# One ring of 27 fields stored in growing DMAs, multiplies that read PSUM, and a new batch order

## The chip, the cores and the metric

The kernel runs on one core of one Trainium2 chip. The metric is device time in microseconds (us), as the median of timed runs. One further execution was recorded by the hardware profiler; its records are the profile and the trace that are quoted here.

## The reference

The input `r_inputs` is a float32 array of 512 rows (the batch), 50 fields and 32 elements per field. `L0_rec_bilinear_kernel` holds one 32x32 matrix for each field.

```python
x = jnp.reshape(inputs, (-1, 50, 32))
proj = jnp.einsum('bfe,feg->bfg', x, bilinear_kernel)
out = proj[:, :, None, :] * x[:, None, :, :]
return out.reshape(B, 50 * 50, 32)
```

Each field of each row is projected by its own matrix, and each projected field is multiplied, element by element, with all 50 fields of the same row. For one batch row and one projected field this gives 50 x 32 = 1600 numbers, 6400 bytes. The whole output is 512 x 2500 x 32 float32, 163.84 MB, against 3.3 MB of `x` and 0.2 MB of weights. The arithmetic is exact float32 throughout.

## The kernel before

The batch is cut into 4 tiles of 128 rows, one row on each SBUF partition (`x_rows`, L35: row = tile x 128 + partition). Each tile has 50 fields. Two fields make a pair; five pairs make a block. So there are 20 blocks of 10 fields, and 100 pairs.

TensorE (`tensor`, L209) transposes each field of `x` from 128x32 to 32x128 through an identity matrix (L213) and multiplies it with its 32x32 weights into `proj_ps` (L222). ScalarE (L174) sits between: it copies the block of `x` to a fixed place, `x_block` (L197), copies the transposed block out of PSUM to `xT` (L185), and copies the finished projection out of PSUM to `proj_sb` in SBUF (L188). `proj_sb` holds the projections of all four tiles, so TensorE and ScalarE run ahead of everything else and are never held back by what follows.

VectorE (L135) does the multiplies. One instruction (`multiply`, L138 to 146) forms a pair: 2 projected fields times 50 fields, 3200 elements on each of 128 partitions, into one of five buffers `ring0` to `ring4` of 12,800 bytes per partition. The very first pair is made in two halves.

SyncE (L95) issues all loads of `x` and then one store DMA for each pair (L107, L114, L116, L119): 99 DMAs of 128 pieces of 12,800 bytes and two of 128 pieces of 6,400 bytes. The 128 pieces lie 320,000 bytes apart in the output. A buffer of the ring is filled again when its store has landed (`stored[s]`, L163), so at most five stores are outstanding. Loads of `x`: five pairs of tile 0, the rest of tile 0, then the three other tiles (L98 to 100). The weights are loaded from ScalarE's queue (L178, L179).

The work is in loops (`tiles_and_blocks`, L84): a first block written out, a loop over blocks 1 to 4 of tile 0, and a nested loop over the tiles 1 to 3.

Of the kernel before, what the change touches and what calls it, by code (L numbers as in the profile page):

```python
# [4 lines left out]
P = 128  # L17


def field_products_kernel(nc: bass.Bass, x: bass.AP, w: bass.AP, out: bass.AP):  # L20
    fp32 = mybir.dt.float32
    ALU = mybir.AluOpType

    B, F, E = x.shape
    TILES = B // P
    ROW = F * E
    PAIRS = F // 2
    K = 2 * E
    RING = 5
    BLOCKS = PAIRS // RING  # L30
    BCOLS = RING * K
    PIECE = 2 * ROW
    assert TILES * P == B and PAIRS * 2 == F and BLOCKS * RING == PAIRS

    x_rows = x.rearrange("(t p) f e -> p t (f e)", p=P)  # L35
    w_rows = w.rearrange("f e g -> e f g")
    out_rows = out.rearrange("(t p) (c q) e -> t p c (q e)", p=P, c=PAIRS)

    with ExitStack() as ctx:
        def sb(name, shape):  # L40
            return ctx.enter_context(nc.sbuf_tensor(name, shape, fp32))
# [6 lines left out]

        x_sb = sb("x_sb", [P, TILES * ROW])
        proj_sb = sb("proj_sb", [P, TILES * ROW])  # L50
        w_sb = sb("w_sb", [E, ROW])
        ident = sb("ident", [P, P])
        x_block = sb("x_block", [P, BCOLS])
        xT = sb("xT", [E, 2 * RING * P])
        ring = [sb(f"ring{s}", [P, PIECE]) for s in range(RING)]

        xT_ps = ps("xT_ps", [E, 3 * 512])
        proj_ps = ps("proj_ps", [P, 512])
# [8 lines left out]
        block_copied = sem("block_copied")  # L67
# [3 lines left out]
        proj_ready = sem("proj_ready")  # L71
        filled = sem("filled")
        half_filled = sem("half_filled")
        half_stored = sem("half_stored")
        stored = [sem(f"stored{s}") for s in range(RING)]

        FIRST_LOTS = [(0, 1), (1, RING)]
        FIRST_AT = [0, 512]  # L80

        def tiles_and_blocks(eng, first, block):  # L84

            first()
            with eng.Fori(1, BLOCKS) as k:
                block(0, k, k)
            with eng.Fori(1, TILES) as t:
                with eng.Fori(0, BLOCKS) as k:  # L90
                    block(t, k, t * BLOCKS + k)

        with nc.Block() as block:

            @block.sync  # L95
            def _(sp):

                sp.dma_start(x_sb[:, 0:BCOLS], x_rows[:, 0, 0:BCOLS]).then_inc(x_head_loaded, 16)  # L98
                sp.dma_start(x_sb[:, BCOLS:ROW], x_rows[:, 0, BCOLS:ROW]).then_inc(x_tile_loaded, 16)
                sp.dma_start(x_sb[:, ROW:TILES * ROW].rearrange("p (t c) -> p t c", c=ROW),  # L100
                             x_rows[:, 1:TILES, :]).then_inc(x_loaded, 16)

                def store(t, k, u):
                    for s in range(RING):

                        sp.wait_ge(filled, u * RING + s + 1)
                        sp.dma_start(out_rows[bass.ds(t, 1), :, bass.ds(k * RING + s, 1), :],  # L107
                                     ring[s][:, :]).then_inc(stored[s], 16)

                def first():  # L110

                    half = PIECE // 2
                    sp.wait_ge(half_filled, 1)
                    sp.dma_start(out_rows[0, :, 0, 0:half], ring[0][:, 0:half]).then_inc(half_stored, 16)  # L114
                    sp.wait_ge(filled, 1)
                    sp.dma_start(out_rows[0, :, 0, half:PIECE], ring[0][:, half:PIECE]).then_inc(stored[0], 16)  # L116
                    for s in range(1, RING):
                        sp.wait_ge(filled, s + 1)
                        sp.dma_start(out_rows[0, :, s, :], ring[s][:, :]).then_inc(stored[s], 16)  # L119

                tiles_and_blocks(sp, first, store)

                sp.wait_ge(half_stored, 16)
                for s in range(RING):
                    sp.wait_ge(stored[s], 16 * TILES * BLOCKS)

            @block.gpsimd
            def _(pool):

                nc.gpsimd.memset(ident[:, :], 0.0).then_inc(ident_zero, 1)  # L130
                pool.wait_ge(ident_zero, 1)
                nc.gpsimd.affine_select(out=ident[:, :], in_=ident[:, :], compare_op=ALU.not_equal, fill=1.0,  # L132
                                        base=0, pattern=[[-1, P]], channel_multiplier=1).then_inc(ident_ready, 1)

            @block.vector  # L135
            def _(dve):

                def multiply(x_col, proj_col, buffer, fields):  # L138

                    return nc.vector.tensor_tensor(  # L140
                        out=buffer.rearrange("p (i j e) -> p i j e", i=fields, e=E),
                        in0=x_sb[:, bass.ds(x_col, ROW)].rearrange("p (a j e) -> p a j e", a=1, e=E)
                        .to_broadcast([P, fields, F, E]),
                        in1=proj_sb[:, bass.ds(proj_col, fields * E)].rearrange("p (i a g) -> p i a g", a=1, g=E)
                        .to_broadcast([P, fields, F, E]),
                        op=ALU.mult)

                def first():
                    half = PIECE // 2
                    dve.wait_ge(x_head_loaded, 16)  # L150
                    dve.wait_ge(x_tile_loaded, 16)
                    dve.wait_ge(proj_ready, 1)
                    multiply(0, 0, ring[0][:, 0:half], 1).then_inc(half_filled, 1)
                    multiply(0, E, ring[0][:, half:PIECE], 1).then_inc(filled, 1)
                    dve.wait_ge(proj_ready, 2)
                    for s in range(1, RING):
                        multiply(0, s * K, ring[s][:, :], 2).then_inc(filled, 1)
                    dve.wait_ge(half_stored, 16)

                def products(t, k, u):  # L160
                    dve.wait_ge(proj_ready, u + 2)
                    for s in range(RING):
                        dve.wait_ge(stored[s], u * 16)  # L163
                        multiply(t * ROW, u * BCOLS + s * K, ring[s][:, :], 2).then_inc(filled, 1)

                first()
                with dve.Fori(1, BLOCKS) as k:  # L167
                    products(0, k, k)
                dve.wait_ge(x_loaded, 16)
                with dve.Fori(1, TILES) as t:  # L170
                    with dve.Fori(0, BLOCKS) as k:
                        products(t, k, t * BLOCKS + k)

            @block.scalar  # L174
            def _(act):

                w_fields = w_sb[:, :].rearrange("e (f g) -> e f g", g=E)
                act.dma_start(w_fields[:, 0:2 * RING, :], w_rows[:, 0:2 * RING, :]).then_inc(w_head_loaded, 16)  # L178
                act.dma_start(w_fields[:, 2 * RING:F, :], w_rows[:, 2 * RING:F, :]).then_inc(w_loaded, 16)  # L179

                def evacuate(lot, a, b, col, at=0):


                    act.wait_ge(transposed, lot + 1)
                    nc.scalar.copy(xT[:, 2 * a * P:2 * b * P],  # L185
                                   xT_ps[:, at:at + 2 * (b - a) * P]).then_inc(xT_ready, 1)
                    act.wait_ge(projected, lot + 1)
                    nc.scalar.copy(proj_sb[:, bass.ds(col, (b - a) * K)],  # L188
                                   proj_ps[:, a * K:b * K]).then_inc(proj_ready, 1)

                def first():
                    for lot, (a, b) in enumerate(FIRST_LOTS):
                        evacuate(lot, a, b, a * K, FIRST_AT[lot])

                def project(t, k, u):

                    nc.scalar.copy(x_block[:, :], x_sb[:, bass.ds(u * BCOLS, BCOLS)]).then_inc(block_copied, 1)  # L197
                    evacuate(u + 1, 0, RING, u * BCOLS)

                first()  # L200
                act.wait_ge(x_tile_loaded, 16)
                with act.Fori(1, BLOCKS) as k:
                    project(0, k, k)
                act.wait_ge(x_loaded, 16)
                with act.Fori(1, TILES) as t:
                    with act.Fori(0, BLOCKS) as k:
                        project(t, k, t * BLOCKS + k)

            @block.tensor  # L209
            def _(pe):  # L210
                def transpose(a, b, src, at=0):
                    for i, f in enumerate(range(2 * a, 2 * b)):
                        last = nc.tensor.transpose(xT_ps[:, at + i * P:at + (i + 1) * P],  # L213
                                                   src[:, f * E:(f + 1) * E], ident[:, :])
                    last.then_inc(transposed, 1)
# [51 lines left out]
```

## Time and profile before

| | |
|---|---|
| median of 3 runs | 401.52 us (401.43 to 401.59) |
| span of the profiled execution | 399.7 us |
| time around the span (median less span) | 1.8 us |
| VectorE busy | 347.6 us, 87% of the span |
| TensorE matmuls busy | 135.7 us, 34%, all in the first half |
| ScalarE busy | 42.6 us, 11% |
| HBM read / written | 3.48 MB / 163.84 MB |
| mean DMA rate over the span | 419 GB/s |

The profiled execution's own time is its span, from the first to the last instruction, and what lies around it. The span is cut into 40 slices of about 10 us in the page; the DMA rate stands at 294, 381 and 415 GB/s in the first three and between 418 and 430 in nearly all that follow, with 360 in the last.

### The profile page before, as it was taken

To read this page: it belongs to the slowest core of one execution; us is meant where nothing else is said; L and a number is where in the kernel's file an instruction comes from. 1 tells how busy PE (TensorE), PEld (TensorE's weight loads), DVE (VectorE), ACT (ScalarE), POOL (GpSimd) and SP (SyncE) were. 2 spreads that over 40 slices of the span, in tenths; PEclk is the share of its full clock that TensorE was granted. 3 is DMA by queue.
4 is the path that set the end of the run, shared out by engine and by line. 5 is a ranking of instruction groups with operands and counts; after the bars stand their busy time and mean duration, and the time that the engine had idled before them with its cause. 6 is when DMAs were issued, how large, how long until landed. Compare 5 with 4: busy or idle time off the path is not lost.

```text
span 399.7 us, 2441 instructions
## 1 busy us (share of the span) xinstructions
PE 135.7 (34%) x600; PEld 113.3 (28%) x600; DVE 347.6 (87%) x101; ACT 42.6 (11%) x62; POOL 0.7 (0%) x6
## 2 busy tenths in 40 slices
PE   5776777766777777766000000000000000000000
PEld 4665566555666666655000000000000000000000
DVE  2899999999989889898998999989899999899930
ACT  2122222222222222222000000000000000000000
POOL 0000000000000000000000000000000000000000
DMA  8999999999999999999999999999999999999998
GB/s 294 381 415 427 429 420 418 430 428 423 420 430 425 420 425 427 424 420 429 428 421 421 430 424 425 423 430 421 425 425 427 423 421 430 423 428 421 430 421 360
DMA packets 16865, 167.34 MB, mean 419 GB/s; under 512 B 3296, under 2 KB 3424, under 8 KB 4192
## 3 DMA queue, kind: packets, MB, share of 16 engines
q1 hardware_dynamic: 15232, 167.12, 99.4%
q10 hardware_dynamic: 1632, 0.20, 0.3%
q8 instruction: 1, 0.02, 0.0%
HBM read 3.48 MB, written 163.84 MB: 419 GB/s over the span
## 4 chain that ended last, share of the span: by engine, by line
DMA 62%; DVE 25%; issue 6%; PE 2%; SPq 0%; DVEq 0%; ACT 0%
DMA out_dram<-ring 61%; DVE ring L140 25%; PE proj_ps L222 1%; DMA x_sb<-in_r_inputs_dram 1%; PE xT_ps L213 1%; SPq L107 0%; DVEq L140 0%; ACT xT L185 0%; ACT proj_sb L188 0%; DVEq L167 0%; DVEq L163 0%
## 5 line engine op out<-in xcount | busy, mean ns | idle before, releaser
L140 DVE TENSOR_TENSOR ring<-x_sb,proj_sb 128x3200 f32 (+2 forms) x101 | 347.6, 3457 | 36.1 <-DMA out_dram<-ring 27.2
L222 PE MATMUL proj_ps<-w_sb,xT 32*128 (+1 forms) x400 | 89.5, 397 | 29.4 <-ACT xT L185 29.4
L222 PEld LDWEIGHTS proj_ps<-w_sb,xT 32*128 32x128 f32 x400 | 86.8, 326 | 39.0 <-issue 37.6
L213 PE MATMUL xT_ps<-ident,x_block 128*32 128x128 f32 x190 | 44.0, 418 | 20.0 <-ACT x_block L197 20.0
L213 PEld LDWEIGHTS xT_ps<-ident,x_block 128*32 128x32 f32 x190 | 25.2, 141 | 32.3 <-ACT x_block L197 22.6
L185 ACT COPY xT<-xT_ps 32x1280 f32<-32x1280 f32 (+2 forms) x21 | 24.4, 1164 | 46.9 <-PE xT_ps L213 46.9
L188 ACT COPY proj_sb<-proj_ps 128x320 f32 (+2 forms) x21 | 8.7, 413 | 97.4 <-PE proj_ps L222 97.4
L197 ACT COPY x_block<-x_sb 128x320 f32 x19 | 8.7, 458 | 0.6 <-issue 0.5
L213 PE MATMUL xT_ps<-ident,x_sb 128*32 128x128 f32 x10 | 2.3, 416 | 3.6 <-DMA x_sb<-in_r_inputs_dram 3.6
L213 PEld LDWEIGHTS xT_ps<-ident,x_sb 128*32 128x32 f32 x10 | 1.3, 141 | 4.0 <-issue 3.5
L185 ACT ACT_TABLE_LOAD x1 | 1.3, 1283 | 1.7 <-PEq L256 1.7
L132 POOL TENSOR_SCALAR_AFFINE_SELECT ident<-ident 128x128 f32<-128x128 f32 x1 | 0.3, 294 | 0.2 <-POOL ident L130 0.2
L130 POOL MEMSET ident<- 128x128 f32 x1 | 0.2, 205 | 0.3 <-POOLq L256 0.3
L256 POOL MEMSET const-bfloat16-1.0<- 128x1 bf16 x1 | 0.1, 102 | 0.0
L256 POOL MEMSET const-uint8-127<- 128x1 uint8 x1 | 0.1, 102 | 0.0
L256 POOL MEMSET const-float32-0.0<- 128x1 f32 x1 | 0.1, 99 | 0.2 <-issue 0.2
L256 POOL MEMSET const-float32-1.0<- 128x1 f32 x1 | 0.1, 99 | 0.0
## 6 DMA issues: line engine op xcount, KB each, us to landing
out_dram<-ring SPq DMA_DIRECT2D x99, 1600.0 KB, 15.3
x_sb<-in_r_inputs_dram SPq DMA_DIRECT2D x1, 2400.0 KB, 10.6
out_dram<-ring SPq DMA_DIRECT2D x2, 800.0 KB, 5.2
x_sb<-in_r_inputs_dram SPq DMA_DIRECT2D x1, 640.0 KB, 4.3
x_sb<-in_r_inputs_dram SPq DMA_DIRECT2D x1, 160.0 KB, 2.7
w_sb<-rec_bilinear_kernel_dram ACTq DMA_DIRECT2D x1, 160.0 KB, 10.9
w_sb<-rec_bilinear_kernel_dram ACTq DMA_DIRECT2D x1, 40.0 KB, 2.9
```

The costliest lines, as they stand in the source:

```text
L130: nc.gpsimd.memset(ident[:, :], 0.0).then_inc(ident_zero, 1)
L132: nc.gpsimd.affine_select(out=ident[:, :], in_=ident[:, :], compare_op=ALU.not_equal, fill=1.0, base=0, pattern=[[-1, P]], channel_multipl ...
L140: return nc.vector.tensor_tensor(out=buffer.rearrange("p (i j e) -> p i j e", i=fields, e=E), in0=x_sb[:, bass.ds(x_col, ROW)].rearrange(" ...
L185: nc.scalar.copy(xT[:, 2 * a * P:2 * b * P], xT_ps[:, at:at + 2 * (b - a) * P]).then_inc(xT_ready, 1)
L188: nc.scalar.copy(proj_sb[:, bass.ds(col, (b - a) * K)], proj_ps[:, a * K:b * K]).then_inc(proj_ready, 1)
L197: nc.scalar.copy(x_block[:, :], x_sb[:, bass.ds(u * BCOLS, BCOLS)]).then_inc(block_copied, 1)
L213: last = nc.tensor.transpose(xT_ps[:, at + i * P:at + (i + 1) * P], src[:, f * E:(f + 1) * E], ident[:, :])
L222: last = nc.tensor.matmul(proj_ps[:, f * E:(f + 1) * E], xT[:, f * P:(f + 1) * P], w_sb[:, bass.ds(w_col + (f - 2 * a) * E, E)], start=Tru ...
L256: nc = _bacc.Bacc("TRN2", target_bir_lowering=False, num_devices=1)
```

## The change

The loops are written out: one straight program for each engine. All 200 fields (4 tiles x 50) are numbered through, and three partitions of that range replace pairs and blocks. `LOTS` (1, 3, then 49 times 4 fields) is what TensorE projects at once, each lot into one of 6 PSUM banks. `CHUNKS` (1, 1, 1, 1, 2, ... up to 9 fields, and 2 at the end; 37 in all) is what one store DMA carries. A multiply covers a stretch between the neighbouring cuts of lots, chunks and tiles (1 to 4 fields).

The five buffers become one ring of 27 fields (172,800 bytes per partition); a multiply may overwrite a field when the chunk that held it has landed, and at most 8 stores are outstanding, each with a semaphore of its own. VectorE reads the projections where TensorE left them, in PSUM; `proj_sb` and its copies are gone, and TensorE may reuse a bank when the multiplies of the lot six before are done. TensorE transposes straight from `x_sb`; `x_block` and its copies are gone. ScalarE is left with the copy of the transposes.

Partition p now holds batch rows 4p to 4p+3 in place of p, p+128, p+256, p+384, so all 200 fields of a partition are one contiguous stretch of the output, and the stretches of neighbouring partitions start 1,280,000 bytes apart. The first two loads of `x` are half a row each (25 fields), the weights after the first four fields come on SyncE's queue behind them, and the three further rows of each partition come last, on the same queue ahead of the stores. SBUF tensors are now aligned to 256 bytes, and the ring is allocated first.

```diff
+RING = 27
+LOTS = [1, 3] + [4] * 49
+BANKS = 6
+IN_FLIGHT = 8
+CHUNKS = [1, 1, 1, 1, 2, 2, 2, 2, 2, 3, 3, 3, 4,
+          4, 4, 5, 5, 6, 3,
+          7, 7, 8, 5] + [9] * 13 + [2]
...
-    x_rows = x.rearrange("(t p) f e -> p t (f e)", p=P)
+    x_rows = x.rearrange("(p t) f e -> p (t f e)", p=P)
...
-    out_rows = out.rearrange("(t p) (c q) e -> t p c (q e)", p=P, c=PAIRS)
+    out_rows = out.rearrange("(p t) q e -> p (t q e)", p=P)
...
-            return ctx.enter_context(nc.sbuf_tensor(name, shape, fp32))
+            return ctx.enter_context(nc.sbuf_tensor(name, shape, fp32, align_bytes=256))
...
+        ring = sb("ring", [P, RING * ROW])
...
+        xT_ps = ps("xT_ps", [E, 2 * 512])
+        proj_ps = ps("proj_ps", [P, BANKS * 512])
...
+                sp.dma_start(x_sb[:, 0:HEAD], x_rows[:, 0:HEAD]).then_inc(x_head_loaded, 16)
+                sp.dma_start(x_sb[:, HEAD:ROW], x_rows[:, HEAD:ROW]).then_inc(x_tile_loaded, 16)
+                sp.dma_start(w_fields[:, 4:F, :], w_rows[:, 4:F, :]).then_inc(w_loaded, 16)
+                sp.dma_start(x_sb[:, ROW:TILES * ROW], x_rows[:, ROW:TILES * ROW]).then_inc(x_loaded, 16)
+
+                for c, (a, b) in enumerate(chunks):
+                    if c >= IN_FLIGHT:
+                        sp.wait_ge(stored[c % IN_FLIGHT], times_stored(c - IN_FLIGHT))
+                    sp.wait_ge(filled, pieces_until[b])
+                    slot = a % RING
+                    sp.dma_start(out_rows[:, a * ROW:b * ROW],
+                                 ring[:, slot * ROW:(slot + b - a) * ROW]).then_inc(stored[c % IN_FLIGHT], 16)
...
+                for a, b in pieces:
+                    if a == F:
+                        dve.wait_ge(x_loaded, 16)
+                    while b > RING and freed <= chunk_of[b - 1 - RING]:
+                        dve.wait_ge(stored[freed % IN_FLIGHT], times_stored(freed))
+                        freed += 1
+                    n = lot_of[a]
+                    dve.wait_ge(projected, n + 1)
...
-                        in1=proj_sb[:, bass.ds(proj_col, fields * E)].rearrange("p (i a g) -> p i a g", a=1, g=E)
+                        in1=proj_ps[:, proj_col:proj_col + fields * E].rearrange("p (i a g) -> p i a g", a=1, g=E)
...
+                act.dma_start(w_fields[:, 0:4, :], w_rows[:, 0:4, :]).then_inc(w_head_loaded, 16)
+                for n, (a, b) in enumerate(lots):
+                    half = (n % 2) * 512
+                    width = (b - a) * P
+                    act.wait_ge(transposed, n + 1)
+                    if n >= 2:
+                        act.wait_ge(projected, n - 1)
+                    nc.scalar.copy(xT[:, half:half + width], xT_ps[:, half:half + width]).then_inc(xT_ready, 1)
...
+                    pe.wait_ge(xT_ready, n + 1)
+                    if n >= BANKS:
+                        pe.wait_ge(filled, pieces_until[lots[n - BANKS][1]])
...
+                transpose(0)
+                pe.wait_ge(w_head_loaded, 16)
+                for n in range(len(lots)):
+                    if n + 1 < len(lots):
+                        transpose(n + 1)
+                    if n == 2:
+                        pe.wait_ge(w_loaded, 16)
+                    project(n)
```

## Rows read from the trace of the kernel before

**Rows 1.** Page: DMA packets, then each queue's packets, MB, share of 16 engines.

```profile
DMA packets 16865, 167.34 MB, mean 419 GB/s; under 512 B 3296, under 2 KB 3424, under 8 KB 4192
...
q1 hardware_dynamic: 15232, 167.12, 99.4%
q10 hardware_dynamic: 1632, 0.20, 0.3%
q8 instruction: 1, 0.02, 0.0%
```

**Rows 2.** Page: the chain that ended last, share of the span by engine.

```profile
DMA 62%; DVE 25%; issue 6%; PE 2%; SPq 0%; DVEq 0%; ACT 0%
```

**Rows 3.** Windows (from:to, length, busy us by engine, PEclk, DMA share, GB/s): start, end.

```profile
12.00:14.50 2.50, 2.03 (x10) 1.34 (x10) 2.41 (x1) 0.42 (x2) 0.00 (x0) 1.00 1.00 420
...
14.00:15.00 1.00, 0.79 (x4) 0.24 (x2) 1.00 (x1) 0.18 (x1) 0.00 (x0) 1.00 0.99 416
15.00:16.00 1.00, 0.00 (x0) 0.00 (x0) 1.00 (x2) 1.00 (x1) 0.00 (x0) 1.00 0.24 96
16.00:17.00 1.00, 0.73 (x4) 0.74 (x4) 1.00 (x1) 0.04 (x1) 0.00 (x0) 1.00 0.78 333
...
398.50:399.70 1.20, 0.00 (x0) 0.00 (x0) 0.00 (x0) 0.00 (x0) 0.00 (x0) 1.00 0.00 0
```

**Rows 4.** Windows of the stores in mid-run: early, tile 1, tiles 2 and 3.

```profile
17.00:30.00 13.00, 10.51 (x48) 9.23 (x47) 13.00 (x5) 2.02 (x3) 0.00 (x0) 1.00 1.00 421
...
110.87:196.64 85.77, 57.32 (x255) 48.19 (x254) 76.83 (x22) 17.21 (x25) 0.00 (x0) 1.00 1.01 425
...
196.64:380.17 183.53, 0.00 (x0) 0.00 (x0) 167.63 (x49) 0.00 (x0) 0.00 (x0) 1.00 1.01 425
```

**Rows 5.** Timeline of VectorE (start us, us, instruction, idle before it and releaser).

```profile
18.90 44.31 DVE L140 TENSOR_TENSOR ring<-x_sb,proj_sb 128x3200 f32<-128x3200 f32 x13
...
110.87 3.49 DVE L140 TENSOR_TENSOR ring<-x_sb,proj_sb 128x3200 f32 x1 [0.32 <-DMA out_dram<-ring]
...
196.64 3.49 DVE L140 TENSOR_TENSOR ring<-x_sb,proj_sb 128x3200 f32 x1 [0.31 <-DMA out_dram<-ring]
...
231.09 3.49 DVE L140 TENSOR_TENSOR ring<-x_sb,proj_sb 128x3200 f32 x1 [0.37 <-DMA out_dram<-ring]
234.87 3.49 DVE L140 TENSOR_TENSOR ring<-x_sb,proj_sb 128x3200 f32 x1 [0.29 <-DMA out_dram<-ring]
...
380.17 3.49 DVE L140 TENSOR_TENSOR ring<-x_sb,proj_sb 128x3200 f32 x1 [0.35 <-DMA out_dram<-ring]
```

**Rows 6.** Groups by line and shape (busy us, mean ns of one, idle before, releaser).

```profile
L140 DVE TENSOR_TENSOR ring<-x_sb,proj_sb 128x3200 f32 x75 | 261.9, 3492 | 26.4 <-DMA out_dram<-ring 26.1 <-ACT proj_sb L188 0.4
...
L213 PE MATMUL xT_ps<-ident,x_block 128*32 128x128 f32 x190 | 44.0, 418 | 20.0 <-ACT x_block L197 20.0
...
L197 ACT COPY x_block<-x_sb 128x320 f32 x19 | 8.7, 458 | 0.6 <-issue 0.5
L188 ACT COPY proj_sb<-proj_ps 128x320 f32 x19 | 8.1, 426 | 91.3 <-PE proj_ps L222 91.3
...
L140 DVE TENSOR_TENSOR ring<-x_sb,proj_sb 128x1600 f32<-128x1600 f32 x2 | 3.6, 1822 | 7.2 <-ACT proj_sb L188 7.2
```

**Rows 7.** Chain of waits in order of time, its first microseconds (start us, us, what).

```profile
0.75 2.67 DMA x_sb<-in_r_inputs_dram
...
6.87 0.21 ACT proj_sb L188
```

**Rows 8.** Timeline of the start: first multiplies, second group of stores.

```profile
7.22 3.56 DVE L140 TENSOR_TENSOR ring<-x_sb,proj_sb 128x1600 f32<-128x1600 f32 x2 [7.22 <-ACT proj_sb L188]
...
15.61 3.73 SPq L119 DMA_DIRECT2D out_dram<-ring  x2
```

**Rows 9.** Page: DMA issues (KB each, median us from issue to landing).

```profile
x_sb<-in_r_inputs_dram SPq DMA_DIRECT2D x1, 2400.0 KB, 10.6
...
w_sb<-rec_bilinear_kernel_dram ACTq DMA_DIRECT2D x1, 160.0 KB, 10.9
```

More of the change, by code:

```diff
@@ L17, with spans @@
 P = 128
+RING = 27
[5 more added lines that the diff above has]
+          7, 7, 8, 5] + [9] * 13 + [2]
+def spans(counts):
+    at = 0
+    for n in counts:
+        yield at, at + n
+        at += n
 def field_products_kernel(nc: bass.Bass, x: bass.AP, w: bass.AP, out: bass.AP):
@@ L26, in field_products_kernel, with times_stored @@
     ROW = F * E
[L27 to L33, printed above, removed]
-    x_rows = x.rearrange("(t p) f e -> p t (f e)", p=P)
+    FIELDS = TILES * F
+    HEAD = ROW // 2
+    lots = list(spans(LOTS))
+    chunks = list(spans(CHUNKS))
+    assert TILES * P == B and lots[-1][1] == FIELDS and chunks[-1][1] == FIELDS
+    assert all(a // RING == (b - 1) // RING for a, b in chunks)
+    cuts = sorted({a for a, _ in lots} | {a for a, _ in chunks} | set(range(0, FIELDS, F)) | {FIELDS})
+    pieces = list(zip(cuts, cuts[1:]))
+    pieces_until = {b: k + 1 for k, (_, b) in enumerate(pieces)}
+    lot_of = [n for n, (a, b) in enumerate(lots) for _ in range(a, b)]
+    chunk_of = [c for c, (a, b) in enumerate(chunks) for _ in range(a, b)]
+    def times_stored(c):
+        return 16 * (c // IN_FLIGHT + 1)
+    x_rows = x.rearrange("(p t) f e -> p (t f e)", p=P)
     w_rows = w.rearrange("f e g -> e f g")
-    out_rows = out.rearrange("(t p) (c q) e -> t p c (q e)", p=P, c=PAIRS)
+    out_rows = out.rearrange("(p t) q e -> p (t q e)", p=P)
     with ExitStack() as ctx:
         def sb(name, shape):
-            return ctx.enter_context(nc.sbuf_tensor(name, shape, fp32))
+            return ctx.enter_context(nc.sbuf_tensor(name, shape, fp32, align_bytes=256))
         def ps(name, shape):
@@ L66, in field_products_kernel @@
         ident_ready = sem("ident_ready")
-        block_copied = sem("block_copied")
         transposed = sem("transposed")
@@ L70, in field_products_kernel @@
         projected = sem("projected")
-        proj_ready = sem("proj_ready")
         filled = sem("filled")
[L73 to L91, printed above, removed]
+        stored = [sem(f"stored{s}") for s in range(IN_FLIGHT)]
+        w_fields = w_sb[:, :].rearrange("e (f g) -> e f g", g=E)
         with nc.Block() as block:
@@ L96, in _ @@
             def _(sp):
[L98 to L125, printed above, removed]
+                sp.dma_start(x_sb[:, 0:HEAD], x_rows[:, 0:HEAD]).then_inc(x_head_loaded, 16)
+                sp.dma_start(x_sb[:, HEAD:ROW], x_rows[:, HEAD:ROW]).then_inc(x_tile_loaded, 16)
+                sp.dma_start(w_fields[:, 4:F, :], w_rows[:, 4:F, :]).then_inc(w_loaded, 16)
+                sp.dma_start(x_sb[:, ROW:TILES * ROW], x_rows[:, ROW:TILES * ROW]).then_inc(x_loaded, 16)
@@ new lines, in _ @@
+                for c, (a, b) in enumerate(chunks):
[5 more added lines that the diff above has]
+                                 ring[:, slot * ROW:(slot + b - a) * ROW]).then_inc(stored[c % IN_FLIGHT], 16)
+                for c in range(len(chunks) - IN_FLIGHT, len(chunks)):
+                    sp.wait_ge(stored[c % IN_FLIGHT], times_stored(c))
@@ L136, in _ @@
             def _(dve):
[L138 to L142, printed above, removed]
+                dve.wait_ge(x_head_loaded, 16)
+                dve.wait_ge(x_tile_loaded, 16)
+                freed = 0
+                for a, b in pieces:
[6 more added lines that the diff above has]
+                    dve.wait_ge(projected, n + 1)
+                    fields = b - a
+                    slot = a % RING
+                    x_col = (a // F) * ROW
+                    proj_col = (n % BANKS) * 512 + (a - lots[n][0]) * E
+                    nc.vector.tensor_tensor(
+                        out=ring[:, slot * ROW:(slot + fields) * ROW].rearrange("p (i j e) -> p i j e", i=fields, e=E),
+                        in0=x_sb[:, x_col:x_col + ROW].rearrange("p (a j e) -> p a j e", a=1, e=E)
@@ L143, in multiply @@
                         .to_broadcast([P, fields, F, E]),
-                        in1=proj_sb[:, bass.ds(proj_col, fields * E)].rearrange("p (i a g) -> p i a g", a=1, g=E)
+                        in1=proj_ps[:, proj_col:proj_col + fields * E].rearrange("p (i a g) -> p i a g", a=1, g=E)
                         .to_broadcast([P, fields, F, E]),
[L146 to L172, printed above, removed]
+                        op=ALU.mult).then_inc(filled, 1)
@@ L174, in _ @@
             @block.scalar
             def _(act):
[L177 to L207, printed above, removed]
+                act.dma_start(w_fields[:, 0:4, :], w_rows[:, 0:4, :]).then_inc(w_head_loaded, 16)
[6 more added lines that the diff above has]
+                    nc.scalar.copy(xT[:, half:half + width], xT_ps[:, half:half + width]).then_inc(xT_ready, 1)
@@ L209, in _, with transpose @@
             @block.tensor
             def _(pe):
[L211 to L214, printed above, removed]
-                    last.then_inc(transposed, 1)
-                def project(lot, a, b, w_col):
-                    pe.wait_ge(xT_ready, lot + 1)
-                    if not isinstance(lot, int) or lot > 0:
-                        pe.wait_ge(proj_ready, lot)
-                    for f in range(2 * a, 2 * b):
-                        last = nc.tensor.matmul(proj_ps[:, f * E:(f + 1) * E], xT[:, f * P:(f + 1) * P],
-                                                w_sb[:, bass.ds(w_col + (f - 2 * a) * E, E)],
-                                                start=True, stop=True)
+                def transpose(n):
+                    a, b = lots[n]
+                    half = (n % 2) * 512
+                    if n >= 2:
+                        pe.wait_ge(xT_ready, n - 1)
+                    if a <= F // 2 < b:
+                        pe.wait_ge(x_tile_loaded, 16)
+                    if a < F < b:
+                        pe.wait_ge(x_loaded, 16)
+                    for i in range(b - a):
+                        last = nc.tensor.transpose(xT_ps[:, half + i * P:half + (i + 1) * P],
+                                                   x_sb[:, (a + i) * E:(a + i + 1) * E], ident[:, :])
+                    last.then_inc(transposed, 1)
@@ new lines, in project @@
+                def project(n):
+                    a, b = lots[n]
+                    half = (n % 2) * 512
+                    bank = (n % BANKS) * 512
+                    pe.wait_ge(xT_ready, n + 1)
+                    if n >= BANKS:
+                        pe.wait_ge(filled, pieces_until[lots[n - BANKS][1]])
+                    for i in range(b - a):
+                        f = (a + i) % F
+                        last = nc.tensor.matmul(proj_ps[:, bank + i * E:bank + (i + 1) * E],
+                                                xT[:, half + i * P:half + (i + 1) * P],
+                                                w_sb[:, f * E:(f + 1) * E], start=True, stop=True)
```

17 lines of the change are left out of this document (1 added, 16 removed).

## The prediction

> **What bounds the kernel now.** I read the page's DMA part first. 167.34 MB go over 16 DMA engines, and the queue that carries loads and stores keeps them busy for 99.4% of the span [rows 1]. The chain of waits says the same from the other side: DMA is 62% of it, VectorE 25% [rows 2]. VectorE is not the limit: run freely it makes 13 pairs in 44.31 us, 3.41 us each [rows 5], against 3.855 us that the DMA engines need for a pair's 1.6384 MB at the 425 GB/s of mid-run [rows 4]; later each multiply waits some 0.35 us for a store to land [rows 5]. So the time is made of four parts, read from the windows. Stores: 163.84 MB at 425 GB/s are 385.5 us. A hole: between 15 and 17 us only 96 and 333 GB/s flow, a loss of (425 - 96)/425 + (425 - 333)/425 = 1.0 us; the second pair is stored only when its multiply is done and its store is issued, at 15.6 us [rows 3, 8]. An end of 1.2 us without data [rows 3]. The rest, 399.7 - 385.5 - 1.0 - 1.2 = 12.0 us, is the input: the last load of `x` lands 10.6 us after an issue that comes about a microsecond after the first, at 0.75 us [rows 7, 9].
>
> A finer reading is needed for two terms below. A store has landed when the last of 16 engines is done. From 110.87 to 196.64 us the multiplies start 85.77/22 = 3.90 us apart, from 196.64 to 380.17 us 183.53/48 = 3.82 us [rows 5], while the bytes flow at 425 GB/s, 3.855 us a store, in both [rows 4]. So the last engine falls behind by 22 x 0.045 = 1.0 us in the first stretch and catches up 48 x 0.035 = 1.7 us in the second.
>
> **The change part by part.**
>
> *The hole.* VectorE's first multiply now waits for `x` and one projected field, not for a block, a ScalarE copy to SBUF (0.21 us [rows 7]) and ten transposes. It starts no later than now, 7.2 us [rows 8]; I expect 5.7 us. That in itself is worth nothing, because stores stand behind the input in the queue until 12.0 us; the input has the same bytes. What counts is whether a chunk is ready when the one before it has left. A field's store is 0.8192 MB, 1.93 us; a field's multiply costs about 1.75 us in small pieces (1.82 us alone [rows 6]), and issue to flow takes about 0.7 us (issue at 15.6, flow in the 16 to 17 window [rows 3, 8]). Starting as late as 7.2 us, the tightest chunks are the fifth, ready at 7.2 + 6 x 1.75 + 0.7 = 18.4 and wanted at 12.0 + 4 x 1.93 = 19.7, and the tenth (17 fields by then), 37.7 against 39.0. There are 1.3 us of cover at least, so the hole goes: -1.0 us. If VectorE started 2 us later than 7.2, some 0.7 us of hole would stay. Later VectorE's lead grows by 0.2 us a field until the ring is full; then two chunks of 9 (35 us) are in the queue while it fills one (9 x 1.7 = 15 us), so no store waits. The waits for the store eight before never come last: only three or four chunks fit in the ring.
>
> *Fewer, larger packets.* Stores go from 99 x 128 + 2 x 128 = 12,928 packets to 37 x 128 = 4,736, for one engine from 808 to 296. What a packet costs beside its bytes: the first two stores carry 6,400-byte packets, and their window runs at 420 GB/s [rows 3], 16 x 6400/420 = 243.8 ns a packet; 12,800 bytes at 425 GB/s are 481.9 ns [rows 4]. The fixed part is 2 x 243.8 - 481.9 = 5.7 ns, completion packets included (one for eight packets, before and after). 512 packets fewer: -2.9 us. From below, the early pairs also run at only 421 GB/s [rows 4], 486.5 ns, which leaves 1.1 ns and -0.6 us, and with one more GB/s of reading error nothing; from above, the 416 GB/s window [rows 3] gives 10.4 ns and -5.3 us. I take -2.9, the value of the two cleanest windows, and keep 0 and -5.3.
>
> *Order of the batch.* Pieces of a store now lie four times as far apart in the output. No row shows this; tile 1 and tiles 2 and 3 run at the same 425 GB/s [rows 4] at far-apart addresses. I take 0 and allow 1% of the stores, 4 us, each way, once for this and alignment together.
>
> *Straight program.* Before, one packet of 0.02 MB of instructions was fetched in the run [rows 1]; at 425/16 GB/s it holds one engine for about 0.6 us. Loops need no reloading; a straight program does. I estimate up to six more packets. As the last engine sets the landing, they cost nothing if they fall on different engines or are caught up as seen above, and 6 x 0.6 = 3.6 us if they pile up on one. I take +0.6, one lag that is still there at the end.
> The Trainium skill bears on this: Runtime: NRT & Kernel Launch, "Instruction fetch mechanics", says that instructions are streamed in blocks of 16 KiB, 256 instructions, and that the cost is mostly hidden. The one packet of 0.02 MB agrees in size; by that rule the term would be 0. Its blocks would make 2441 executed instructions some 9 blocks, as an estimate.
>
> *Projections in PSUM, copies gone.* ScalarE loses its 426 ns and 458 ns copies per block [rows 6]; it was never the limit: 0. TensorE works 135.7 us for 200 fields, 0.68 us a field, and now must wait for banks, but 6 banks are 24 fields ahead of a VectorE that takes 1.7 us a field: 0. Queued behind that wait are the transposes of later lots only. For VectorE, reading PSUM costs nothing while it stays below 1.93 us a field; the nearest row is ScalarE, which copies 128x320 from PSUM in 426 ns and from SBUF in 458 ns [rows 6]. The bounds are 0 and a rival below.
>
> *Loads.* The weights move from ScalarE's queue, where they took 10.9 us beside the loads [rows 9], into SyncE's, ahead of the last load of `x` and of all stores. They hold the engines for the same packets: 1,632 packets took 0.3% of 16 engines' span [rows 1], 1.2 us per engine, before as after: 0. TensorE needs them only for the third lot.
>
> *Sum.* 399.7 - 1.0 - 2.9 + 0.6 = 396.4 us of span, and the same 1.8 us around it (median 401.5 less span 399.7): 398.2 us.
>
> **The rivals.**
>
> *The whole stream gets faster.* Multiplies at 231.09 and 234.87 us start 3.78 us apart [rows 5]: an engine out of step with the others moved its share at 433 GB/s equivalent, where the 16 together do 425. If large packets bring all to that, stores take 163.84/0.433 = 378.4 us, 7.1 less: 399.7 - 1.0 - 7.1 + 0.6 = 392.2, with 1.8 around it 394.0 us. Against it: that is a single engine catching up, and the long windows hold 425 for all of them [rows 4].
> The Trainium skill has a rule that goes this way: DMA: Bandwidth & Descriptors, "How a descriptor splits into AXI transactions", says that a transfer that doesn't start on 256 bytes spends extra beats, and the change aligns to 256; the same page puts the ceiling at 435 GB/s. At that ceiling the stores would take 376.6 us and the kernel 392.2. No row here shows where the buffers start.
>
> *The packets don't matter.* The two lower readings of the packet term hold, or large packets are cut up again. Then only the hole goes: 399.7 - 1.0 + 0.6 = 399.3, 401.1 us, no change that can be told.
>
> *Slower: instruction packets pile up on one DMA engine.* A store's landing, and the end, wait for that engine. It decides once its lag passes the 3.9 us that hole and packets give. Where the last engine did not catch up it lost 1.0 us in 86 us; with six packets that each leave 1.0 us, 399.7 - 3.9 + 6.0 = 401.8, 403.6 us. For it: one packet already goes with a lag of that order. Against: it was caught up in the second half.
>
> *Slower: VectorE reads PSUM slowly.* It decides from 13% (1.93 against 1.705 us a field). At 25% more, 7 + 200 x 2.13 + 6 = 439, 441 us. ScalarE's two copies speak against it.
>
> **How the numbers follow.** Forecast 0.51 (its own range 395.5 to 400.5), faster stream 0.20, packets without effect 0.16, instruction packets 0.09, PSUM 0.04. A measurement of this kernel can tell 0.2%, 0.8 us, from no change: faster is below 400.7. The forecast counts as faster but for 0.01, the faster stream wholly, and of the third case 0.06; that is 0.76. No change is 0.01 and 0.10 of the third: 0.11. Slower is 0.13. The range runs from 392.5, 1.5 us below the faster stream, to 401.5, just past the third case.
>
> **What would show it.** Hole: no window between 12 us and the end below 400 GB/s. Packets: some 7,250 packets on the main queue (4,736 of stores, the rest loads and completions) in place of 15,232, and 428 GB/s in mid-run; 433 would speak for the first rival, 425 for the second. Instructions: more packets on q8, and landings, seen as starts of multiplies after a wait, that slip against the flow of bytes. PSUM: four fields should take about 6.8 us. The forecast is wrong if VectorE is no longer waiting for stores in mid-run, or if a window shows the rate falling below 425.

## The result and the profile after

The changed kernel takes 396.09 us (396.0 to 396.27, four runs), the kernel before in the same session 401.48 us: a ratio of 0.9864, with a 95% interval of 0.9853 to 0.9876, 5.4 us less. The forecast was 398.2 us, 3.3 us less, in a range of 392.5 to 401.5.

The page of the kernel after, first the span, then the lines that answer to [rows 1, 2]:

```profile
span 394.0 us, 1569 instructions
...
DMA packets 7398, 167.41 MB, mean 425 GB/s; under 512 B 2272, under 2 KB 2272, under 8 KB 3040
...
q1 hardware_dynamic: 7248, 167.31, 98.9%
q8 instruction: 4, 0.07, 0.1%
q10 hardware_dynamic: 144, 0.02, 0.0%
q14 instruction: 2, 0.02, 0.0%
...
DVE 48%; DMA 32%; issue 10%; PE 1%; SPq 0%; DVEq 0%
```

The main queue carries 7,248 packets, some 7,250 as counted ahead. Six packets of instructions were fetched, four on q8 and two of half the size on q14, where one was. VectorE has taken DMA's place in the chain, 48% against [rows 2]; that is how the chain is followed through a deeper ring, not a new limit: VectorE works without a pause from 60 to 235 us while its lead grows, and waits for landed stores from 235 us on.

Windows of the kernel after, start and mid-run (columns as in [rows 3, 4]):

```profile
12.00:14.00 2.00, 2.00 (x10) 1.88 (x10) 2.00 (x2) 0.57 (x1) 0.00 (x0) 1.00 1.00 416
...
15.00:16.00 1.00, 1.00 (x6) 1.00 (x6) 1.00 (x1) 0.55 (x1) 0.00 (x0) 1.00 1.00 416
16.00:17.00 1.00, 1.00 (x6) 0.87 (x7) 1.00 (x2) 0.00 (x0) 0.00 (x0) 1.00 1.05 442
...
17.00:30.00 13.00, 13.00 (x58) 10.12 (x56) 13.00 (x5) 2.87 (x5) 0.00 (x0) 1.00 1.02 431
...
196.64:380.17 183.53, 46.43 (x196) 36.55 (x196) 149.20 (x31) 8.61 (x15) 0.00 (x0) 1.00 1.01 435
```

The hole is filled: 416 and 442 GB/s where [rows 3] had 96 and 333. Mid-run flows at 435 in place of 425 [rows 4]. At that rate the 163.84 MB would take 376.6 us, 8.9 less than the 385.5 of before, and with the hole the span should have fallen by 9.9 us. It fell by 5.7. More than half of the other 4 us went at the end. Windows of the end, first before, then after:

```profile
397.00:398.00 1.00, 0.00 (x0) 0.00 (x0) 0.00 (x0) 0.00 (x0) 0.00 (x0) 1.00 1.06 448
398.00:399.00 1.00, 0.00 (x0) 0.00 (x0) 0.00 (x0) 0.00 (x0) 0.00 (x0) 1.00 0.16 64
```

```profile
388.00:390.00 2.00, 0.00 (x0) 0.00 (x0) 0.00 (x0) 0.00 (x0) 0.00 (x0) 1.00 0.84 358
390.00:391.00 1.00, 0.00 (x0) 0.00 (x0) 0.00 (x0) 0.00 (x0) 0.00 (x0) 1.00 0.27 115
391.00:392.00 1.00, 0.00 (x0) 0.00 (x0) 0.00 (x0) 0.00 (x0) 0.00 (x0) 1.00 0.12 51
392.00:393.00 1.00, 0.00 (x0) 0.00 (x0) 0.00 (x0) 0.00 (x0) 0.00 (x0) 1.00 0.09 38
```

Before, all 16 DMA engines stop within a microsecond. After, the rate falls in steps from 390 us on. One engine at work is 425/16 = 27 GB/s; 51 and 38 GB/s are one or two engines that still carry their share while the others are done (a packet counts where it starts). The time is that of the last engine.

The trace has this engine by engine: a store lands 16 times, once for each engine. Before, the last store's 16 landings fall between 398.57 and 399.28 us, with their median, the middle engine, at 398.73. After, the median is at 390.41 us and the last two at 392.83 and 393.50. So the middle engine gained 8.3 us and the last one 5.8: its lag behind the middle one rose from 0.5 to 3.1 us.

VectorE's groups by shape and two of its instructions in order of time, against [rows 5, 6]:

```profile
L130 DVE TENSOR_TENSOR ring<-x_sb,proj_ps 128x6400 f32<-128x6400 f32 x25 | 169.5, 6815 | 3.5 <-DMA out_dram<-ring 3.5
...
L130 DVE TENSOR_TENSOR ring<-x_sb,proj_ps 128x3200 f32<-128x3200 f32 x19 | 65.4, 3481 | 3.6 <-DMA out_dram<-ring 3.6
```

```profile
6.12 1.82 DVE L130 TENSOR_TENSOR ring<-x_sb,proj_ps 128x1600 f32<-128x1600 f32 x1 [6.12 <-PE proj_ps L177]
...
253.21 15.35 DVE L130 TENSOR_TENSOR ring<-x_sb,proj_ps 128x6400 f32<-128x6400 f32 x4 [1.74 <-DMA out_dram<-ring]
```

A pair takes 3481 ns with its projection in PSUM, 3492 with it in SBUF. The first multiply starts at 6.12 us (5.7 expected, 7.22 before).

### The profile page after: what moved, and what is told of

Same layout as the page of the kernel before. It is cut to its first block, busy times and chain, and to the rows that moved or that the text cites. A ratio compares the mean times of both kernels' runs of the same rounds, so it can differ in the third digit from the quotient of the medians.

```text
span 394.0 us, 1569 instructions
## 1 busy us (share of the span) xinstructions
PE 142.2 (36%) x600; PEld 110.4 (28%) x600; DVE 339.3 (86%) x78; ACT 30.1 (8%) x52; POOL 0.7 (0%) x6
## 3 DMA queue, kind: packets, MB, share of 16 engines
q1 hardware_dynamic: 7248, 167.31, 98.9%
HBM read 3.48 MB, written 163.84 MB: 425 GB/s over the span
## 4 chain that ended last, share of the span: by engine, by line
DVE 48%; DMA 32%; issue 10%; PE 1%; SPq 0%; DVEq 0%
DVE ring L130 48%; DMA out_dram<-ring 31%; DMA x_sb<-in_r_inputs_dram 1%; PE proj_ps L177 1%; PE xT_ps L163 1%; SPq L97 0%; DVEq L125 0%; DVEq L122 0%
## 5 line engine op out<-in xcount | busy, mean ns | idle before, releaser
L130 DVE TENSOR_TENSOR ring<-x_sb,proj_ps 128x6400 f32<-128x6400 f32 (+3 forms) x78 | 339.3, 4422 | 20.0 <-DMA out_dram<-ring 13.4
L177 PE MATMUL proj_ps<-w_sb,xT 32*128 32x32 f32 x400 | 94.6, 396 | 168.7 <-DVE ring L130 168.7
L177 PEld LDWEIGHTS proj_ps<-w_sb,xT 32*128 32x128 f32 x400 | 88.9, 323 | 191.0 <-issue 190.6
L163 PE MATMUL xT_ps<-ident,x_sb 128*32 128x128 f32 x200 | 51.7, 414 | 4.4 <-DMA x_sb<-in_r_inputs_dram 4.4
L148 ACT COPY xT<-xT_ps 32x512 f32<-32x512 f32 (+2 forms) x51 | 28.8, 566 | 270.1 <-PE xT_ps L163 270.1
L163 PEld LDWEIGHTS xT_ps<-ident,x_sb 128*32 128x32 f32 x200 | 21.5, 128 | 13.8 <-issue 4.4
```

The lines of the kernel that those rows point to most:

```text
L130: nc.vector.tensor_tensor(out=ring[:, slot * ROW:(slot + fields) * ROW].rearrange("p (i j e) -> p i j e", i=fields, e=E), in0=x_sb[:, x_co ...
L148: nc.scalar.copy(xT[:, half:half + width], xT_ps[:, half:half + width]).then_inc(xT_ready, 1)
L163: last = nc.tensor.transpose(xT_ps[:, half + i * P:half + (i + 1) * P], x_sb[:, (a + i) * E:(a + i + 1) * E], ident[:, :])
L177: last = nc.tensor.matmul(proj_ps[:, bank + i * E:bank + (i + 1) * E], xT[:, half + i * P:half + (i + 1) * P], w_sb[:, f * E:(f + 1) * E], ...
```

## Experiments

Two questions were open: what made the stream faster (size of the packets, where the buffers start, order of the batch), and what made the last engine late.

### Alignment alone, order alone

e1 is the kernel before with aligned tensors:

```diff
-            return ctx.enter_context(nc.sbuf_tensor(name, shape, fp32))
+            return ctx.enter_context(nc.sbuf_tensor(name, shape, fp32, align_bytes=256))
```

> The kernel before with one edit: every SBUF tensor starts on 256 bytes. Three theories for why stores flow at 434 GB/s after and 425 before. A (where the buffers start): the store packets of before start off a 256-byte boundary and each takes a little longer; then this edit alone brings mid-run to 430 to 432 GB/s and the time to 397 to 398.5 us. O (order of the batch): 425 GB/s as before, 401.5 us. S (packet size): 425 GB/s as before, 401.5 us.

Measured: 401.25 us, ratio to before 0.9992 (0.9983 to 1.0001). Windows of e1:

```profile
17.00:380.00 363.00, 125.77 (x558) 105.50 (x557) 335.43 (x97) 37.91 (x55) 0.00 (x0) 1.00 1.01 430
...
394.00:396.00 2.00, 0.00 (x0) 0.00 (x0) 0.00 (x0) 0.00 (x0) 0.00 (x0) 1.00 0.09 38
396.00:398.00 2.00, 0.00 (x0) 0.00 (x0) 0.00 (x0) 0.00 (x0) 0.00 (x0) 1.00 0.06 26
```

A was right on the flow, 430 GB/s for 425, and wrong on the time. From 394 to 398 us 38 and 26 GB/s flow, one engine or two. Of the last store's 16 landings 14 fall by 393.97 us, one at 395.60 and the last at 399.08; the median, 393.88, is 4.8 us earlier than before, and the time is still that of the last engine.

e2 is the kernel before with the new order of the batch:

```diff
-    x_rows = x.rearrange("(t p) f e -> p t (f e)", p=P)
+    x_rows = x.rearrange("(p t) f e -> p t (f e)", p=P)
-    out_rows = out.rearrange("(t p) (c q) e -> t p c (q e)", p=P, c=PAIRS)
+    out_rows = out.rearrange("(p t) (c q) e -> t p c (q e)", p=P, c=PAIRS)
```

> The kernel before with one edit: the new order of the batch (partition p holds rows 4p to 4p+3) in loads and stores. O: mid-run rises to 430 to 432 GB/s and the time falls to 397 to 398.5 us. A and S: 425 GB/s, 401.5 us.

Measured: 401.5 us, ratio 0.9999 (0.999 to 1.0008), 425 GB/s from 17 to 380 us. The order is worth nothing; O falls.

e3 is the kernel after with its ring 128 bytes off the boundary:

```diff
-        ring = sb("ring", [P, RING * ROW])
+        ring = sb("ring", [P, 32 + RING * ROW])[:, 32:32 + RING * ROW]
```

> The kernel after with one edit: the ring starts 128 bytes behind a 256-byte boundary. A: if the loss is a fixed number of beats per packet, large packets hide it and the time is 396 to 397 us; if it grows with the bytes, mid-run falls to 428 to 430 GB/s and the time is 399 to 401 us. O and S: 434 GB/s, 396.1 us.

Measured: 395.99 us, as the kernel after, with a flow of 433 GB/s. Windows of e3:

```profile
17.00:380.00 363.00, 129.59 (x548) 100.77 (x546) 328.90 (x74) 25.83 (x45) 0.00 (x0) 1.00 1.00 433
```

The median landing of the last store is at 390.86 us, against 390.41 in the kernel after. Large packets hide the start of the buffer, as the first half of A's expectation had it; O and S expected the same time here, and it is e1's flow that speaks for A.

### Packet size

e4 is the kernel after with 106 stores of mostly 12,800-byte packets:

```diff
-CHUNKS = [1, 1, 1, 1, 2, 2, 2, 2, 2, 3, 3, 3, 4,
-          4, 4, 5, 5, 6, 3,
-          7, 7, 8, 5] + [9] * 13 + [2]
+CHUNKS = [1, 1, 1, 1] + [2] * 11 + [1] + ([2] * 13 + [1]) * 6 + [2] * 5 + [1]
```

> The kernel after with one edit: after the first four, stores carry 2 fields (12,800-byte packets) in place of up to 9; 106 stores in place of 37. S: 552 more packets for each engine at 5.7 ns (my prediction's figure) to 8.4 ns cost 3.1 to 4.6 us, 399 to 400.7 us. If size is all that matters, mid-run falls to 425 GB/s and the time is 401 us or more less the hole, 400.5. A and O: most of the gain stays, 396.5 to 398 us.

Measured: 400.5 us, ratio to before 0.9973 (0.9963 to 0.9983). Windows of e4:

```profile
17.00:380.00 363.00, 129.52 (x548) 100.69 (x546) 331.85 (x126) 25.83 (x45) 0.00 (x0) 1.00 1.01 429
...
394.00:396.00 2.00, 0.00 (x0) 0.00 (x0) 0.00 (x0) 0.00 (x0) 0.00 (x0) 1.00 0.08 35
396.00:398.00 2.00, 0.00 (x0) 0.00 (x0) 0.00 (x0) 0.00 (x0) 0.00 (x0) 1.00 0.05 19
```

The same data go out in smaller packets, and 4.4 of the 5.4 us are gone. 552 more packets for each engine cost 4.4 us of time: 8.0 ns a packet. Not all of this is the packets' own, because 69 more stores, 52 more multiplies and in all 1819 executed instructions in place of 1569 come with them. The middle engine's last landing goes from 390.41 to 393.71 us, 3.3 us or 6.0 ns a packet; the rest is the last engine's lag, 4.4 us in place of 3.1. What is left, 1.1 us against before and 0.75 against e1, which is aligned as e4 is, is of the hole's size. The flow is that of e1, 429 and 430 GB/s, and the end is again one engine's.

### Why one engine is late

Theory N: it loses time for each instruction that the core executes. Rival U: it is slow by itself. First all work of TensorE and ScalarE was left out of e1 (e7), of the kernel before (e8) and of the kernel after (e9); the edit is the same in all, shown for e9 (the output is another):

```diff
...
-                    dve.wait_ge(projected, n + 1)
...
-                        in1=proj_ps[:, proj_col:proj_col + fields * E].rearrange("p (i a g) -> p i a g", a=1, g=E)
+                        in1=x_sb[:, proj_col:proj_col + fields * E].rearrange("p (i a g) -> p i a g", a=1, g=E)
...
-                for n, (a, b) in enumerate(lots):
...
-            @block.tensor
...
```

> The kernel before, aligned to 256 bytes as in e1, with all of TensorE's and ScalarE's work left out (VectorE multiplies x by x, so the output is another). In e1 fifteen engines finish 4.8 us earlier than before and one engine 5.3 us after them. Theory N: that one engine loses about 2 ns for each instruction that the core executes, so the instructions of TensorE and ScalarE make the end late; then the end comes at 396 to 398 us here. Rival U: that engine is slow by itself, whatever the other engines do: 400.2 us (e1's 401.25 less the hole at the start, which goes because VectorE waits for nothing).

> The kernel before, not aligned, with all of TensorE's and ScalarE's work left out (VectorE multiplies x by x). N and U both: fifteen engines at 425 GB/s set the end, 400.2 to 400.8 us (before less the hole). Beside e7 it tells what alignment is worth when no engine is late: N 3 to 4.5 us, U nothing.

> The kernel after with all of TensorE's and ScalarE's work left out (VectorE multiplies x by x). N: the late engine of the last 3.6 us is nearly gone, and with it the instruction packets: 393 to 393.8 us. U: 396.1 us.

Measured: e7 396.73 us (ratio to before 0.9878, 0.9863 to 0.9893), e8 399.22 us (0.9945, 0.9931 to 0.9958), e9 393.25 us (0.9791, 0.9778 to 0.9805; five executions took 393.03 to 393.35 us, two 394.93 and 395.26). Windows of e7, of e8 and of e9's execution of 395.26 us, the only one of e9 with a trace (columns: VectorE, GpSimd, PEclk, DMA share, GB/s):

```profile
17.00:380.00 363.00, 336.13 (x97) 0.00 (x0) 1.00 1.01 430
...
392.00:393.00 1.00, 0.00 (x0) 0.00 (x0) 1.00 0.58 243
393.00:394.00 1.00, 0.00 (x0) 0.00 (x0) 1.00 0.09 38
```

```profile
17.00:380.00 363.00, 334.88 (x97) 0.00 (x0) 1.00 1.01 427
...
200.00:370.00 170.00, 153.86 (x45) 0.00 (x0) 1.00 1.01 425
```

```profile
390.00:391.00 1.00, 0.00 (x0) 0.00 (x0) 1.00 0.09 38
391.00:392.00 1.00, 0.00 (x0) 0.00 (x0) 1.00 0.06 26
```

e7 flows at the 430 GB/s of e1 and now ends where the flow ends: the single engine's tail is one window, not two of 2 us. So alignment is worth 2.5 us (e8 less e7) once no engine is far behind, and nothing while one is. e8 came out a microsecond under both expectations; its unaligned stores flow at 430 GB/s up to about 120 us and at 425 after, so the loss of a buffer off the boundary isn't there all the time. Why it sets in is open.

e7 speaks against U. But in e9's execution of 395.26 us one engine is late with 191 executed instructions and no packet on q8. When the lag is lost can be read from the landings. The table has the lag of the last engine in us (the last of a store's 16 landings less their median; the two columns in the middle are means over the stores that land in that stretch):

| | first store | 25 to 50 us | 175 to 200 us | last store |
|---|---|---|---|---|
| before | 0.4 | 0.2 | 2.1 | 0.5 |
| e1 (before, aligned) | 0.3 | 0.5 | 4.4 | 5.2 |
| e7 (e1 without TensorE, ScalarE) | 0.9 | 0.9 | 0.9 | 1.5 |
| kernel after | 1.3 | 2.8 | 2.5 | 3.1 |
| e9 (execution of 395.26 us) | 2.4 | 2.4 | 2.5 | 2.6 |

In e1 the lag grows by 3.9 us while TensorE works (its last matmul ends at 188.7 us) and by 0.8 us in the 200 us after; in e7 it stands still until 200 us. That is N's loss at work. The one packet of instructions in e1, at 59 us, is not it: it fell on another engine, the last but one, which stays 1.7 us behind. In the kernel before the lag steps from 0.4 to 2.0 us with its one packet, also at 59 us, is 2.1 us when TensorE finishes, and is caught up afterwards, among engines that flow at 425 GB/s. In the kernel after most of it is there by 50 us: 1.3 us at the first store, and 1.4 us more between the stores that land at 23.6 and 27.4 us, while the first packet on q8 is fetched. e9 has 2.4 us at its first store, with 191 instructions in its whole run. So the lag has more than one source: executed instructions, steps that come with a packet of instructions, and something at the start that differs from execution to execution and is open.

Then instructions were added: e5 does each matmul twice, e11 runs 800 memsets on the idle GpSimd.

```diff
...
+                        for _ in range(2):
+                            last = nc.tensor.matmul(proj_ps[:, bank + i * E:bank + (i + 1) * E],
...
```

```diff
...
+                for i in range(800):
+                    nc.gpsimd.memset(scrap[:, i:i + 1], 0.0)
```

> The kernel after with each projection matmul done twice: 800 more instructions on a TensorE that is never late, and about three more instruction packets. N: 800 x 2.1 ns = 1.7 us more lag and up to 1.5 us for packets: 397.5 to 399 us, with the flow of bytes in mid-run unchanged at 434 GB/s. U: 396.1 us, or 396.1 to 397 if only the packets count.

> The kernel after with 800 memsets of one element per partition on GpSimd, which is otherwise idle and for which nobody waits; they write a scrap tile and move no data by DMA. In e5 800 more matmuls cost 1.8 us at the end. N (a loss for each instruction, of whatever engine, with the instruction packets that bring it): 397.3 to 398.5 us, and some three more packets on q8. T (it was TensorE's own work, not the number of instructions): 396.1 us.

Measured: e5 397.87 us (ratio to before 0.9907, 0.9892 to 0.9922), e11 397.08 us (0.989, 0.9874 to 0.9907). The page and the end windows of e5, then the group and the page of e11:

```profile
q8 instruction: 8, 0.13, 0.1%
```

```profile
17.00:380.00 363.00, 214.66 (x946) 185.31 (x946) 330.51 (x74) 26.40 (x46) 0.00 (x0) 1.00 1.01 434
...
392.00:394.00 2.00, 0.00 (x0) 0.00 (x0) 0.00 (x0) 0.00 (x0) 0.00 (x0) 1.00 0.06 26
394.00:395.00 1.00, 0.00 (x0) 0.00 (x0) 0.00 (x0) 0.00 (x0) 0.00 (x0) 1.00 0.06 26
```

```profile
L113 POOL MEMSET scrap<- 128x1 f32 x800 | 26.7, 98 | 3.2 <-issue 3.2
...
q8 instruction: 4, 0.07, 0.1%
q14 instruction: 8, 0.07, 0.0%
```

In e5 the flow is as in the kernel after, 434 GB/s; one engine works alone, at 26 GB/s, from 392 to 395 us. 800 instructions that nobody waits for cost 1.8 us there and 1.0 us in e11, on an engine with nothing else to do, against N's 1.2 at least. So it isn't TensorE's work as such: T's 396.1 us lies below all four executions of e11, 396.9 to 397.67. But N's one price for every instruction doesn't hold either, and e11's 1.0 us is the less certain of the two, as its interval meets that of the kernel after (0.9876 at the upper end). The three more packets on q8 that were expected of e11 did not come: it has four, as the kernel after, and eight on q14 for two. e5 has eight on q8 and two on q14. No experiment took the instructions and the packets that bring them apart.

### A version with fewer instructions

e6 transposes four fields by one instruction and projects them by one matmul against weights on the diagonal of a 128x128 block:

```diff
...
+                    nc.tensor.transpose(xT_ps[0:(b - a) * E, half:half + P],
+                                        x_sb[:, a * E:b * E], ident[:, :]).then_inc(transposed, 1)
...
+                    nc.tensor.matmul(proj_ps[:, bank:bank + rows], xT[0:rows, half:half + P],
+                                     w_sb[0:rows, col:col + rows], start=True, stop=True).then_inc(projected, 1)
...
```

> The kernel after with TensorE's work in fewer instructions: four fields are transposed by one instruction and projected by one matmul against weights that stand on the diagonal of a 128x128 block; some 300 weight loads and matmuls in place of 1200. N (the last engine loses about 2 ns for each instruction, and about a microsecond for an instruction packet on it): 900 x 2.1 = 1.9 us less lag, 393.5 to 394.5 us. U (that engine is slow by itself): 396.1 us. If the later last load of x opens a hole at the start, up to 1 us is lost again, seen in the windows before 15 us.

Measured: 395.93 us, ratio to before 0.986 (0.9843 to 0.9876), no better than the kernel after. Windows of e6:

```profile
6.00:8.00 2.00, 2.00 (x10) 1.71 (x10) 1.27 (x1) 0.80 (x3) 0.00 (x0) 1.00 0.72 259
...
10.00:12.00 2.00, 0.09 (x1) 0.00 (x0) 2.00 (x3) 0.27 (x1) 0.00 (x0) 1.00 1.17 307
12.00:14.00 2.00, 0.11 (x1) 0.14 (x1) 2.00 (x3) 0.00 (x0) 0.00 (x0) 0.78 0.77 291
...
391.00:392.00 1.00, 0.00 (x0) 0.00 (x0) 0.00 (x0) 0.00 (x0) 0.00 (x0) 0.50 0.46 192
392.00:393.00 1.00, 0.00 (x0) 0.00 (x0) 0.00 (x0) 0.00 (x0) 0.00 (x0) 0.50 0.12 51
```

The tail is a microsecond and a half, but the start lost: (430 - 259)/430 x 2 + (430 - 307)/430 x 2 + (430 - 291)/430 x 2 = 2.0 us below 430 GB/s (the kernel after loses some there too, at 398 GB/s from 8 to 12 us). The last load of `x` was issued behind six weight loads. TensorE's granted clock is 0.50, 1.2 of 2.4 GHz, from about 13 us on, after it had stood idle; nobody waited for it: two of the four executions kept a clock of 1.00 and took 395.82 and 396.18 us. e10 puts the load of `x` ahead of most of the weights (edit against e6):

```diff
...
-                    sp.dma_start(*w_block(i, 0, 1)).then_inc(w_head_loaded, 16)
-                sp.wait_ge(w_zero, 1)
-                for i in range(4):
-                    sp.dma_start(*w_block(i, 1, 13 if i < 2 else 12)).then_inc(w_loaded, 16)
+                    sp.dma_start(*w_block(i, 0, 3)).then_inc(w_head_loaded, 16)
                 sp.dma_start(x_sb[:, ROW:TILES * ROW], x_rows[:, ROW:TILES * ROW]).then_inc(x_loaded, 16)
+                sp.wait_ge(w_zero, 1)
+                for i in range(4):
+                    sp.dma_start(*w_block(i, 3, 13 if i < 2 else 12)).then_inc(w_loaded, 16)
...
```

> The same edit as in e6, with the last load of x ahead of most of the weights again (only those of 12 fields stand before it). In e6 the last engine ended 2.0 us less behind the first than in the kernel after, as N said, but windows between 6 and 14 us ran at 259 to 394 GB/s and lost about 2 us. N and this reading of e6: the hole goes and the gain shows, 393.8 to 394.8 us. If the late engine does not set the time after all: 395.9 us, as e6.

Measured: 394.53 us (393.98 to 395.09), ratio to before 0.9822 (0.9809 to 0.9835): faster than both kernels (its interval lies below that of the kernel after, 0.9853 to 0.9876). Windows of e10:

```profile
6.00:8.00 2.00, 2.00 (x10) 1.77 (x10) 1.12 (x1) 0.80 (x3) 0.00 (x0) 1.00 0.99 422
...
10.00:12.00 2.00, 0.00 (x0) 0.00 (x0) 2.00 (x2) 0.00 (x0) 0.00 (x0) 1.00 0.95 258
12.00:14.00 2.00, 1.08 (x5) 1.08 (x6) 2.00 (x3) 0.03 (x1) 0.00 (x0) 1.00 1.03 425
...
390.00:391.00 1.00, 0.00 (x0) 0.00 (x0) 0.00 (x0) 0.00 (x0) 0.00 (x0) 1.00 0.09 38
391.00:392.00 1.00, 0.00 (x0) 0.00 (x0) 0.00 (x0) 0.00 (x0) 0.00 (x0) 1.00 0.03 13
```

The weights' small packets still hold the rate at 258 GB/s between 10 and 12 us; 1.3 us remain above the 393.25 us of e9.

## Why the prediction was right, and where it was not

*What bounds it.* Right: the stores' stream bounds both kernels. But a stream is 16 engines, and the prediction summed their mean rate and one lag of 0.6 us. The time is the last engine's, which the second reading ahead of the sum had seen fall behind and catch up.

*The hole, -1.0.* Right: the windows of the kernel after show no gap, and the 1.1 us that e4 leaves against before are of its size.

*Packets, -2.9.* The mechanism was right. With aligned buffers the price was too: 6.0 ns a packet on the middle engine (e4 against the kernel after) where 5.7 were read. That is in part luck, as the windows beside the one taken gave 1.1 and 10.4 ns. In the time e4 shows 8.0 ns, 4.1 us for 512 packets, inside the bounds of 0 and 5.3; the difference is lag. From the kernel before, which is not aligned, to e3, which is not either, the middle engine's last landing moves by 7.9 us (398.73 to 390.86), 6.9 without the hole: there large packets also save what the start of the buffer costs small ones. This gain was not in the sum.

*Order and alignment, 0 with 4 us each way.* Order: zero (e2). Alignment by itself: zero on the time, as taken, but for two other reasons. In the kernel before (e1) it makes the middle engine 4.8 us earlier, and the last engine only 0.2 us (399.28 to 399.08). In the kernel after (e3) it hardly moves any, 433 against 434 GB/s. By the Trainium skill, DMA: Bandwidth & Descriptors, "How a descriptor splits into AXI transactions", a transfer that doesn't start on 256 bytes costs extra beats. The flow at 12,800 bytes agrees (425 GB/s before, 430 in e1), and the time did not follow.

*Straight program, +0.6.* The number of packets, six, lay inside the estimate of up to seven. The lag was mis-sized, and the sum had no term for its other two sources: the last engine ends 3.1 us behind the middle one where it ended 0.5 behind before, 2.5 us more. The first packet on q8 comes with 1.4 us of it, where 0.6 were taken for a packet; 1.3 us are there at the first store, which no term had. Executed instructions, 1569 in place of 2441, should take some away; e5 and e11 price 800 of them with their packets at 1.8 and 1.0 us.

*Projections in PSUM, loads.* Right: 3481 against 3492 ns a pair; the weights in SyncE's queue left no hole, though e6 shows what that costs when the last load of `x` is issued some 2.5 us later.

*Rivals.* The faster stream came true as a stream (435 GB/s, 433 forecast) and not as a time: 8.3 us of it reached the middle engine, and 2.5 us of these were given back by the last one. Packets without effect: refuted by e4. Instruction packets on one engine: a lag is there, 3 us at the end, but below the 3.9 us from which it decides. PSUM: refuted.

*Signs.* Two that should have spoken against the forecast came: VectorE does not wait for stores from 60 to 235 us, because its lead grows that long in the deeper ring, and the rate falls to 358 GB/s and less from 388 us on. The first does not change what bounds the kernel, as the stream runs at 434 GB/s meanwhile; the second is the late engine.

The forecast missed 2.1 us, and it was near in part by luck. The middle engine gained 8.3 us, where hole and packets were to give 3.9; the last engine's lag grew by 2.5 us, where 0.6 were taken. The two misses go opposite ways.

## What to carry to other kernels

Where transfers bound the time, look at the last microseconds in narrow windows before you price anything: a rate that falls in steps to a sixteenth says that one DMA engine is late, and then a higher mean rate buys nothing until that engine has less to do. Fewer, larger packets help every engine, the late one too; alignment of the kernel before (e1) helped only the others. Instructions that nobody waits for weren't free here.

## What the runs showed of the hardware

One of the 16 DMA engines ended up to 5.2 us behind the middle one (e1). Part of it goes with the instructions that the core executes: in e1 the lag grew by 3.9 us while TensorE worked and by 0.8 us after; 800 more instructions with their packets cost 1.0 to 1.8 us; leaving out TensorE and ScalarE took 2.8 us from the kernel after (396.09 to 393.25) and 4.5 us, the hole of about 1 us included, from the aligned kernel before (401.25 to 396.73). Part of it doesn't: one execution of e9, with 191 instructions, had 2.4 us of lag at its first store. Every timed run here was also recorded with its span, so whether the loss belongs to the instructions or to their recording is open. Packets of 12,800 bytes cost each engine 6.0 ns each over those of up to 57,600, and 8.0 ns in the time. Off a 256-byte boundary the flow was 425 GB/s in place of 430 with the small packets (in e8 only from about 120 us on), and 433 in place of 434 with the large ones. Destinations 0.32 MB or 1.28 MB apart made no difference (401.63 and 401.5 us).
